# A graph network's third pass: three products with the parts of a weight as one VectorE operation

## What was changed

The three multiplications of a batch become one of 3 x 500 elements, with `w_eq` repeated over the parts and each weight over the 50 places. For that the parts of the weight lie beside each other for each pair of columns, and `w_dh` has the parts inside the pair.

```diff
-        w_dh = oh_half[...].rearrange("p (a k g j c) -> p a k g j c", a=2, k=3, j=WC, c=2)
+        w_dh = oh_half[...].rearrange("p (a g k j c) -> p a g k j c", a=2, k=3, j=WC, c=2)
...
-        w_part = h3_words[...].bitcast(BF16).rearrange("p (k c) -> p k c", k=3)
+        w_part = h3_words[...].bitcast(BF16).rearrange("p (g k c) -> p g k c", k=3, c=2)
...
             def onehots_weighted(b, k):
                 c0 = b * (4 * BW) + k * BW
+                g0 = b * (2 * BW) + k * (BW // 2)
...
-                for part in range(3):
-                    last = v.tensor_tensor(w_dh[:, k % 2, part], w_eq[:, k % 2],
-                                           pairs(w_part[:, part, ds(c0, BW)], WC), ALU.mult)
-                last.then_inc(s_oh, 1)
+                shape = [P, BW // 2, 3, WC, 2]
+                v.tensor_tensor(w_dh[:, k % 2], w_eq[:, k % 2].unsqueeze(2).to_broadcast(shape),
+                                w_part[:, ds(g0, BW // 2)].unsqueeze(3).to_broadcast(shape), ALU.mult).then_inc(s_oh, 1)
...
-                rest = ew1C[:, 0:WN]
+                rest = ew1C[:, 0:WN].rearrange("p (g c) -> p g c", c=2)
                 for k in range(2):
-                    v.tensor_copy(w_part[:, k, :], rest).then_inc(s_wpart, 1)
+                    v.tensor_copy(w_part[:, :, k, :], rest).then_inc(s_wpart, 1)
...
-                            mm = t_.matmul(to, w_lo[:, i % 2, w // 2, :, w % 2], w_dh[:, i % 2, part, w // 2, :, w % 2],
+                            mm = t_.matmul(to, w_lo[:, i % 2, w // 2, :, w % 2], w_dh[:, i % 2, w // 2, part, :, w % 2],
```

More of the change, by code:

```diff
@@ L299, in gnn_kernel @@
         w_lo = oh_half[:, 0:2 * BW * P].rearrange("p (a g j c) -> p a g j c", a=2, j=P, c=2)
-        w_dh = oh_half[:, 2 * BW * P:2 * BW * (P + 3 * WC)].rearrange("p (a k g j c) -> p a k g j c", a=2, k=3, j=WC, c=2)
+        w_dh = oh_half[:, 2 * BW * P:2 * BW * (P + 3 * WC)].rearrange("p (a g k j c) -> p a g k j c", a=2, k=3, j=WC, c=2)
         w_eq = sb("w_eq", [P, 2, WC * BW], BF16).rearrange("p a (g j c) -> p a g j c", j=WC, c=2)
@@ L311, in gnn_kernel @@
         WN = ND * GB * BW
-        w_part = h3_words[:, v_end:v_end + 3 * WN // 2].bitcast(BF16).rearrange("p (k c) -> p k c", k=3)
+        w_part = h3_words[:, v_end:v_end + 3 * WN // 2].bitcast(BF16).rearrange("p (g k c) -> p g k c", k=3, c=2)
         bank = [ctx.enter_context(nc.psum_tensor(f"bank{i}", [P, 512], F32))[:, :] for i in range(8)]
@@ L930, in fast_weighted_onehots @@
                 dve.wait_ge(s_pdv, 2 * NT)
-                rest = ew1C[:, 0:WN]
+                rest = ew1C[:, 0:WN].rearrange("p (g c) -> p g c", c=2)
                 for k in range(2):
-                    v.tensor_copy(w_part[:, k, :], rest).then_inc(s_wpart, 1)
+                    v.tensor_copy(w_part[:, :, k, :], rest).then_inc(s_wpart, 1)
                     dve.wait_ge(s_wpart, 2 * k + 1)
-                    v.tensor_tensor(rest, rest, w_part[:, k, :], ALU.subtract).then_inc(s_wpart, 1)
+                    v.tensor_tensor(rest, rest, w_part[:, :, k, :], ALU.subtract).then_inc(s_wpart, 1)
                     dve.wait_ge(s_wpart, 2 * k + 2)
-                v.tensor_copy(w_part[:, 2, :], rest).then_inc(v_ready, 1)
+                v.tensor_copy(w_part[:, :, 2, :], rest).then_inc(v_ready, 1)
                 dve.wait_ge(v_ready, 1)
```

## What the kernel has to compute

```python
def _L0_gnn_ref(feat, eweight, W1, b1, W2, b2, src, dst):
    ...
    h = _graph_conv(feat, W1, b1, src, dst, out_norm, in_norm, n)
    h = jax.nn.relu(h)
    h = _graph_conv(h, W2, b2, src, dst, out_norm, in_norm, n)
    msg = h[src] * eweight
    return jax.ops.segment_sum(msg, dst, num_segments=n)

edge_index = jnp.stack([src, dst])
h = jnp.maximum(_layernorm(x, axis=-1), 0.0)
x = x + _L0_gnn_ref(h, edge_weight1, L0_gnn_W1, L0_gnn_b1, L0_gnn_W2, L0_gnn_b2, src, dst)
h = jnp.maximum(_layernorm(x, axis=-1), 0.0)
x = x + _L1_gnn_ref(h, edge_index, edge_type_16, edge_weight, ...)
return x
```

## Baseline

| | before |
|---|---|
| median of 3 runs | 1981.2 us (1980.96 to 1984.17) |
| the profiled execution, its own time | 1982.92 us |
| its span in the trace | 1981.0 us |
| granted TensorE clock, mean | 0.835 of full speed |
| busy PE / DVE / ACT / POOL | 1488.9 / 1227.1 / 353.5 / 1132.3 us |
| three products (L868), busy | 128.2 us in 360 operations |
| gathers of the third pass (L543), busy | 213.3 us in 196 |

### Profiler output for the unedited kernel

The page is one execution under the profiler, slowest core; times in us unless marked ns, Lnnn a source line. Parts: engine busy times, 40 slices in busy tenths (PEclk is TensorE's granted clock), DMA queues, the critical chain, the costliest instruction groups (busy, mean ns, idle before and its releaser), DMA issues.

```text
span 1981.0 us, 42856 instructions
## 1 busy us (share of the span) xinstructions
PE 1488.9 (75%) x16090; PEld 1117.8 (56%) x16187; DVE 1227.1 (62%) x3817; ACT 353.5 (18%) x801; POOL 1132.3 (57%) x1090
## 2 busy tenths in 40 slices
PE   0742899679679899965777877778887887877786
PEld 0732556335477677743656655655665665665564
DVE  6986999550388889863544555554455455455554
ACT  5044555200022222230010000010000001000000
POOL 0400000880177777416777777777777777777773
PEclk9985899889859989976878888887788778888887
DMA  3200220023111111103232223222222223222221
GB/s 114 66 28 0 105 105 2 15 91 117 41 48 47 45 48 49 27 22 89 81 80 79 80 79 81 80 79 79 79 80 81 79 79 80 77 79 79 81 78 39
DMA packets 65584, 132.92 MB, mean 67 GB/s; under 512 B 20113, under 2 KB 45752, under 8 KB 64225
## 3 DMA queue, kind: packets, MB, share of 16 engines
q0 software_dynamic: 49216, 99.10, 18.8%
q1 hardware_dynamic: 16282, 32.55, 4.6%
HBM read 114.32 MB, written 17.24 MB: 66 GB/s over the span
## 4 chain that ended last, share of the span: by engine, by line
POOL 32%; PE 23%; issue 18%; DVE 17%; DMA 7%; ACT 2%; DVEq 1%; POOLq 1%; SPq 0%; ACTq 0%
POOL arena L567 26%; POOL H L543 6%; PE bank L1621 6%; PE bank L1463 6%; DMA arena<-table_scratch,arena 4%; DVE oh_words L854 4%; PE bank L1641 2%; PE bank L1624 1%; PE bank L1467 1%; DVE aggT L384 1%; PE bank L1440 1%; PE bank L1626 1%; DVE arena L711 1%; PE bank L1480 1%; DVE arena L1061 1%
## 5 line engine op out<-in xcount | busy, mean ns | idle before, releaser
L567 POOL DMA_INDIRECT arena<-table_scratch,arena x831 | 797.7, 960 | 268.7 <-issue 247.4
L1621 PE MATMUL bank<-arena 128*128 128x256 bf16 (+15 forms) x3369 | 591.3, 283 | 184.9 <-DVE arena L1043 121.3
L1624 PE MATMUL bank<-arena 128*128 128x48 bf16 x2493 | 508.0, 225 | 0.0
L1621 PEld LDWEIGHTS bank<-arena 128*128 128x128 bf16 x3369 | 314.0, 110 | 137.1 <-DMA arena<-table_scratch,arena 62.3
L1036 DVE TENSOR_TENSOR arena<-arena 128x80 bf16<-128x80 bf16 (+1 forms) x342 | 86.2, 293 | 379.7 <-PE bank L1626 379.6
L1624 PEld LDWEIGHTS bank<-arena 128*128 128x128 bf16 x2493 | 278.0, 112 | 1.3
L1463 PE MATMUL bank<-arena,H 128*128 128x400 bf16 x1200 | 235.5, 343 | 27.9 <-DVE H L386 27.9
L543 POOL DMA_INDIRECT H<-table_scratch,H x196 | 213.3, 1088 | 64.9 <-issue 53.9
L1323 ACT COPY arena<-bank 128x512 f32<-128x512 f32 x98 | 59.0, 602 | 883.4 <-PE bank L1626 883.4
L1040 DVE TENSOR_SCALAR arena<-iota_h,arena 128x256 bf16<-128x256 int16 x831 | 180.7, 294 | 0.0
L1463 PEld LDWEIGHTS bank<-arena,H 128*128 128x128 bf16 x1200 | 109.7, 100 | 102.6 <-DVE H L386 20.5
(11 more groups left out here) (258 smaller groups left out, 1827.1 us busy)
## 6 DMA issues: line engine op xcount, KB each, us to landing
arena<-table_scratch,arena POOLq DMA_INDIRECT x831
spill_scratch<-arena SPq DMA_DIRECT2D x4, 2500.0 KB, 7.8
arena<-spill_scratch SPq DMA_DIRECT2D x4, 2500.0 KB, 8.7
H<-table_scratch,H POOLq DMA_INDIRECT x196
table_scratch<-H SPq DMA_DIRECT2D x5, 480.0 KB, 2.9
table_scratch<-H SPq DMA_DIRECT2D x1, 1600.0 KB, 7.1
out_dram<-arena SPq DMA_DIRECT2D x24, 64.0 KB
edge_scratch<-arena SPq DMA_DIRECT2D x1, 1208.5 KB
```

The source lines that it names most:

```text
L567: g.indirect_dma_start(ring[:, n, :], None, table3, bass.IndirectOffsetOnAxis(ap=idxs[:, n:n + 1], axis=0)).then_inc(landed[n // RJ], 16)
L1621: t_.matmul(bank[q % 2][:, (a0 - q * QD) * R:(a1 - q * QD) * R], row, seg[:, (a0 - d0) * R:(a1 - d0) * R], start=False, stop=False, skip_g ...
L1624: t_.matmul(bank[2][:, 0:3 * P].rearrange("p (k d) -> p k d", d=P)[:, :, d0:d0 + RD], row, tim, start=False, stop=False, skip_group_check= ...
```

## On the chip

Change in run time: +1.2%.

The kernel with the one operation took 2002.8 us (median of 4 runs, 2000.55 to 2010.53), beside 1981.08 us for the kernel before (4 runs, 1977.95 to 1984.17). The ratio is 1.0117 with a 95% interval of 1.0085 to 1.0149: slower, by 1.2%, which is clear of the noise. The profiled execution took 2001.58 us, its span is 1999.8 us (before: 1982.92 and 1981.0).

What follows compares the result with a forecast made beforehand. The prediction took the stream of gathers to set the third pass's pace for about half of it, more than VectorE; +9 us from held gathers and -2 us from VectorE gave +7 us, 1988 us, 8 in 10 between 1975 and 2005.

Steps and rivals of the forecast that it cites:

- a third of the size: Whole kernel: slower by 7 us, to 1988 us; slower by over 0.2% was given a chance of 0.54.
- One operation of 1500 elements costs 0.94 us, against 1.07 for three.: VectorE's products in the third pass: 0.53 ns an element, saving 0.13 us a batch, 16 us in 120 batches.
- GpSimd is kept out until the VectorE operation in hand ends, less 0.13 us.: Third pass: a gather starting amid a VectorE operation is held; examples read as held for 0.52 and 0.15 us.
- That is 0.095 us a gather, 19 us for 196.: Third pass: evenly scattered gathers meet holding of 0.33 instead of 0.08 a batch; the difference is spread over 2.64 us.
- the way to a gain: Third pass: gathers in step with VectorE seldom meet the long operation, the shorter batch counts in full; ends at 1975 us.
- the same sum: Holding summed over evenly scattered starts; for two operations 0.18 a batch, 4 us more than before, 1982 to 1989 us.
- The stream of gathers sets the pace for about half of the pass, so 9 us reach the end.: Third pass, 535 to 853 us: of 19 us added to the gathers, 9 us lengthen the kernel.
- VectorE's saving is worth 2 us on the path.: Third pass: of 16 us saved on VectorE, 2 us count, as it holds TensorE up for about 6 us.
- +9 and -2: Terms for the kernel's end: 9 us added by held gathers, 2 us saved on VectorE, together +7 us.

## Looking back

### Why the forecast had the right sign and a third of the size

The main cause: a gather that GpSimd issues is held while a VectorE operation with two inputs runs, and joining the three products made the gathers of the third pass, which set its pace, be held longer. The 196 gathers took 232.2 us in place of 213.3, and the stream of them 20.0 us longer from first to last start. The pass ended 19.4 us later, the profiled kernel 18.7 us (2001.58 against 1982.92). The holding grew in two ways. The products, one operation of 0.931 us instead of three of 0.41 us, held gathers for 20.6 us in sum, against 7.5. And VectorE's round of one batch, where nothing holds it up, became shorter, 1.91 us where it was 2.05, and the gathers fell into step with the one-hots of 1280 elements (0.82 us), which the change left alone: these held gathers for 23.8 us, against 15.9. (A gather's hold is its time above 0.94 us, put down to the operation that ends 0.12 us after the point 0.94 us before the gather's end.) With the operation cut back to three in the same layout the kernel took 1984.51 us, beside 1982.9 for the kernel before; with the gathers left out of both kernels the change gained 13.5 us (1951.76 to 1938.27).

Point by point:

- *One operation of 1500 elements costs 0.94 us, against 1.07 for three.* Right: 0.931 us. The repeated operands do not slow it.
- *GpSimd is kept out until the VectorE operation in hand ends, less 0.13 us.* Right, to 0.01 us: a gather that started 0.14 us into an operation of 0.93 was held until 0.12 us before its end, and took 1.61 us in place of 0.94. Of the 120 gathers of the kernel after that took over 0.96 us, 118 end 0.94 us after a point 0.08 to 0.13 us before the end of a VectorE operation.
- *That is 0.095 us a gather, 19 us for 196.* The size was right, 18.9 us, but by luck. The sum took the starts as spread evenly over the batch and counted the products alone. These added 13.1 us; the one-hots of 1280 elements, which the sum left as they were, added 7.9, and the one-hots of 500 elements gave back 2.1. The trace shows the gathers in step with VectorE's round (1.91 us between two held gathers, 1.92 between two of the long operations). The forecast named such a step as the way to a gain, with the gathers falling beside the long operation; here many fell just behind the start of one. And with the products in two operations, of 0.617 and 0.460 us, the same sum gave 1110 ns a gather where 1070 were measured, and the kernel took 1983.11 us, no more than before.
- *The stream of gathers sets the pace for about half of the pass, so 9 us reach the end.* This step failed. All of it reached the end: the stream's last start moved by 21.0 us, of which 1.0 us was there before the pass began, and the pass's end by 19.4. The stream had almost no slack. It had waited 5.2 us for TensorE in the whole pass before (2.4 after), and the rest of its idle time of 64.9 us lay in its own issuing (53.9) and its own copies of row numbers (5.8). TensorE's work after the last gather is a nearly fixed rest: from the last gather's start to the last batch's last product of one-hots it took 33.9 us before and 32.3 after. That TensorE worked between its waits for rows does not make it a second limit: the stream went on all the while.
- *VectorE's saving is worth 2 us on the path.* Near enough while the gathers set the pace: TensorE's wait for products in the running pass went from 5.7 us (15.0 less the first 9.3) to nothing (9.1, all of it the first), and VectorE's idle time waiting for TensorE rose from 37.1 to 66.4 us. So the time saved on VectorE became waiting. It is worth 13.5 us where no gathers run.

So the stream's 20.0 us, less the 1.6 by which the rest behind it became shorter, stand where +9 and -2 were put down; the median moved by 21.7 us, with an interval of 17 to 30 us by the ratio.

The Trainium skill, "SBUF — State Buffer", section "Who interferes with whom", says that a VectorE instruction with two inputs in SBUF contends with a GpSimd instruction that reads SBUF, because its second input comes through a read interface that both share. The runs agree as far as they reach: the operations here have two inputs in SBUF, an indirect gather takes its row numbers from SBUF, and it was held for 0.67 us by one operation of 0.93. The same section says that in a probe such an operation did not stall DMA, and infers as the reason that the making of descriptors needs only the write interface; for these indirect gathers the trace shows a hold all the same, and the measurement decides. Two operations of the second layer in the kernel before, each on 128 elements a partition, agree with the first sentence. L1061 takes one of its two wide inputs from PSUM (`bank`): 57 of the second layer's gathers (L567) started during it with more than 0.16 us of it to run, and none took over 0.96 us. L1079 takes both from SBUF: four started during it with so much to run, and all were held and took 0.99 to 1.05 us (one of either, start and duration in us):

```profile
1010.12 0.35 DVE L1061 SCALAR_TENSOR_TENSOR arena<-bank,arena 128x128 f32<-128x128 f32 x1
1010.18 0.95 POOL L567 DMA_INDIRECT arena<-table_scratch,arena  x1 [0.30 <-PE bank L1626]
...
1701.01 0.29 DVE L1079 TENSOR_TENSOR arena<-arena,gammab 128x128 f32<-128x128 f32 x1
1701.07 1.05 POOL L567 DMA_INDIRECT arena<-table_scratch,arena  x1 [0.30 <-issue]
```

Whether it is the reading of the row numbers or the descriptors that waits was not tried.

### What to carry to other kernels

Joining small VectorE operations saves their fixed cost, here 0.14 us for three. But it lengthens the longest stretch for which a gather of GpSimd can be held, and it shortens the loop's round, which can bring the gathers into step with another operation of the loop (27 of the 45 longest holds here). Where a self-paced stream of gathers sets the end, look first at how long its single gathers take beside the shortest one (here 1.088 us on average against 0.940 at least), and at what VectorE was doing when the long ones started; try cutting long operations there, and join them where no gathers run. A stream that waits for almost nobody passes nearly every lost microsecond on to the end, even if the engine that follows it looks busy.

### What the runs showed that was not expected

The gathers and VectorE fall into step. With three short products 106 of 196 gathers took between 1.0 and 1.2 us, held a little each time; with the long one 81 took 1.0 us or less and 45 took 1.5 or more. With the products in two operations 116 gathers took 1.0 us or less and only 2 took 1.5 or more, and the mean was 1070 ns, below the 1088 of the kernel before, although the longer of the two was longer than any product there: in its round of 1.98 us 19 gathers start within 0.06 us ahead of the one-hots of 1280 elements and get through in 0.94 to 0.97 us.

Without the gathers the change was worth 13.5 us. So in the full kernel two effects of the same edit stand against each other, and in the median the gain can't be seen.
